# A hybrid layer's second attention: weighted values as quadrant products in two parts, and the second FFN's normalised rows on POOL

## The edit

The weighted values become products of 64 rows by 64 columns: a key block of 64 meets only the queries that may see it. They are computed in two parts: in part 0 the upper rows work on pair 0 and the lower on pair 1, in part 1 the other way round, and part 1 is issued in the next step, between the two pairs' scores. For this the tokens of attention b lie in the order of the blocks 0, 1, 3, 2, and the result is in two banks. The banks of other results move, and q and k have two banks. The scores are signalled pair by pair. DVE copies the values behind two maxima; ScalarE takes the exponentials of pair 0 in front of and between its copies. Between its two divisions POOL makes the second FFN's normalised rows, which DVE made.

```diff
+PLACES = QUERIES[0] + QUERIES[1]
+KEYS = (((0, 1),), ((0, 2),), ((0, 2), (3, 4)), ((0, 4),))
...
+    k = HALF * np.array(PLACES)[k // HALF] + k % HALF
...
+        turn_ps = (bank[0], jb)
+        later = wide[:, 3 * 512:4 * 512]
+        late = [[-HALF, 2], [1, HALF]]
...
-            def divide(b, j):
-                n = (b, j)
-                for x in range(2):
-                    pool.wait_ge(b_r, 2 * nth(n) + x + 1)
-                    for t in range(T):
-                        px = view(pb, p_at(n, x, 0, t), [[BLOCKS * P, 2], [1, (t + 1) * P]])
-                        last = nc.gpsimd.tensor_tensor(
-                            px, px, view(prec, m_at(n, x) + t * 2, [[1, 2], [0, (t + 1) * P]]), ALU.mult)
-                    last.then_inc(b_n, 1)
+            def divide(n, x):
+                pool.wait_ge(b_r, 2 * nth(n) + x + 1)
+                for t in range(T):
+                    px = view(pb, p_at(n, x, 0, t), [[BLOCKS * P, 2], [1, (t + 1) * P]])
+                    last = nc.gpsimd.tensor_tensor(
+                        px, px, view(prec, m_at(n, x) + t * 2, [[1, 2], [0, (t + 1) * P]]), ALU.mult)
+                last.then_inc(b_n, 1)
+
+            def norm_rows(k, g):
+
+                lo, n = GROUPS[k][g]
+                pool.wait_ge(f_rs, k * NG + g + 1)
+                for t in range(lo, lo + n):
+                    x = place_of(k, t) * D
+                    last = nc.gpsimd.tensor_scalar(pack[:, t * ROW:t * ROW + D], xres[:, x:x + D],
+                                                   fmv[:, 2 * t:2 * t + 1], rr[:, lo + n + t:lo + n + t + 1],
+                                                   ALU.subtract, ALU.mult)
+                last.then_inc(f_vh, 1)
 
             def step(b, j):
                 n = (b, j)
-                divide(b, j)
+                divide(n, 0)
+                g = due("powers", at(b, j - 1))
+                if g is not None:
+                    norm_rows(1, g)
+                divide(n, 1)
...
             def step(b, j):
                 n, n1 = (b, j), at(b, j + 1)
                 bv = b + j // 2
+                if ok(n1):
+                    exp_b(n1, 0, [0])
                 if ok(n):
                     copy_p(n, 0, 1)
                     copy_p(n, 0, 0)
                 if ok(n1):
-                    exp_b(n1, 0, [0])
+                    exp_b(n1, 0, [1])
                 if some(bv) and j != 1 or some(b) and j == 1:
                     copy_v(n, (j + 2) % STEPS)
                 if ok(n):
                     copy_p(n, 1, 1)
                 if ok(n1):
-                    exp_b(n1, 0, [1])
                     exp_b(n1, 1)
...
             def project_qk(n, x):
-                need(pe, b_qk, 2 * nth(n) + x)
+
+                if x == 0:
+                    if nth(n) > 2:
+                        pe.wait_ge(b_z, nth(n) - 2)
+                    else:
+                        need(pe, b_qk, 2 * nth(n) - 1)
+                else:
+                    need(pe, b_mx, 2 * nth(n))
+                    need(pe, b_qk, 2 * nth(n))
                 if n[1] == 0:
                     pe.wait_ge(b_xTs, n[0] + 1)
                 for i in range(2):
                     c = i * HB * DHB + (2 * n[1] + x) * P
-                    last = nc.tensor.matmul(jb[:, i * L:(i + 1) * L], wb[:, c:c + P], xnT[:, 0:L], start=True, stop=True)
+                    last = nc.tensor.matmul((bank[1], later)[x][:, i * L:(i + 1) * L], wb[:, c:c + P], xnT[:, 0:L],
+                                            start=True, stop=True)
                 last.then_inc(b_j, 1)
...
                     for half, q in enumerate(QUERIES[t]):
-                        for hh in range(2):
-                            rows, n = slice(hh * DHB, (hh + 1) * DHB), (q + 1) * HALF
-                            c = (2 * x + hh) * 512 + t * P
-                            last = nc.tensor.matmul(wide[half * HALF:(half + 1) * HALF, c:c + n],
-                                                    qk[rows, r + q * HALF:r + (q + 1) * HALF],
-                                                    qk[rows, r + L:r + L + n],
-                                                    start=t == 0, stop=t == T - 1, skip_group_check=True)
-                if x == 1:
-                    last.then_inc(b_s, 1)
+                        for lo, hi in KEYS[q]:
+                            for hh in range(2):
+                                rows, at_q = slice(hh * DHB, (hh + 1) * DHB), r + (t * 2 + half) * HALF
+                                c = (2 * x + hh) * 512 + t * P
+                                last = nc.tensor.matmul(
+                                    wide[half * HALF:(half + 1) * HALF, c + lo * HALF:c + hi * HALF],
+                                    qk[rows, at_q:at_q + HALF], qk[rows, r + L + lo * HALF:r + L + hi * HALF],
+                                    start=t == 0, stop=t == T - 1, skip_group_check=True)
+                last.then_inc(b_s, 1)
...
-            def values_b(n):
-                pe.wait_ge(b_pa, 3 * nth(n) + 3)
-                pe.wait_ge(b_pd, nth(n) + 1)
-                pe.wait_ge(b_v, least(nth(n) + 3, NB * STEPS))
-                need(pe, b_z, nth(n))
-                for x in range(2):
-                    for kt in range(T):
+            def values_b(n, part):
+
+                if part == 0:
+                    pe.wait_ge(b_pa, 3 * nth(n) + 3)
+                    pe.wait_ge(b_pd, nth(n) + 1)
+                    pe.wait_ge(b_v, least(nth(n) + 3, NB * STEPS))
+                    if ok(at(n[0], n[1] + 2)):
+                        pe.wait_ge(b_qk, 2 * nth(n) + 5)
+                    need(pe, b_z, nth(n))
+                else:
+                    pe.wait_ge(b_ph, nth(n) + 1)
+                for kt in range(T):
+                    for r in range(2):
+                        x, k, rows = r ^ part, QUERIES[kt][r], slice(r * HALF, (r + 1) * HALF)
                         for hh in range(2):
-                            c = (2 * x + hh) * BLOCKS * P + kt * 2 * P
+                            c = (2 * x + hh) * BLOCKS * P + kt * 2 * P + k % 2 * HALF
                             v = (kt * HB + 2 * (2 * n[1] + x) + hh) * DHB
-                            last = nc.tensor.matmul(bank[2][hh * DHB:(hh + 1) * DHB, x * L + kt * P:(x + 1) * L],
-                                                    vb[:, v:v + DHB], pT[:, c:c + L - kt * P], start=kt == 0,
-                                                    stop=kt == T - 1, skip_group_check=True)
-                last.then_inc(b_pv, 1)
+                            last = nc.tensor.matmul((bank[1], bank[2])[x][hh * DHB:(hh + 1) * DHB, k * HALF:L],
+                                                    vb[rows, v:v + DHB], pT[rows, c:c + L - k * HALF],
+                                                    start=kt == 0 and part == 0, stop=kt == T - 1 and part == 1,
+                                                    skip_group_check=True)
+                last.then_inc((b_ph, b_pv)[part], 1)
 
             def step(b, j):
                 n, n1, n2 = (b, j), at(b, j + 1), at(b, j + 2)
                 bv = b + j // 2
                 if ok(n1):
                     scores_b(n1, 0)
+                if ok(at(b, j - 1)):
+                    values_b(at(b, j - 1), 1)
+                if ok(n1):
                     scores_b(n1, 1)
...
-                    values_b(n)
+                    values_b(n, 0)
...
             def copy_z(n):
                 dve.wait_ge(b_pv, nth(n) + 1)
                 c = 2 * n[1] * L
-                nc.vector.tensor_copy(zT[:, c:c + 2 * L], bank[2][:]).then_inc(b_z, 1)
+                nc.vector.tensor_copy(zT[:, c:c + 2 * L], view(wide, 6 * 512, [[512, 2], [1, L]])).then_inc(b_z, 1)
...
             def step(b, j):
                 n, n1, n2 = (b, j), at(b, j + 1), at(b, j + 2)
                 bv = b + j // 2
+                if ok(n1):
+                    scored(n1, 0)
+                    for t in range(T):
+                        max_b(n1, 0, 0, t)
+                if ok(n):
+                    invert(n, 1)
                 if ok(at(b, j - 1)):
                     copy_z(at(b, j - 1))
-                if ok(n):
-                    invert(n, 1)
                 if ok(n1):
-                    scored(n1)
+                    for t in range(T):
+                        max_b(n1, 0, 1, t)
+                    scored(n1, 1)
                     for hh in range(2):
                         for t in range(T):
-                            max_b(n1, 0, hh, t)
+                            max_b(n1, 1, hh, t)
                 if ok(n2):
                     copy_qk(n2, 0)
-                if ok(n1):
-                    max_b(n1, 1, 0, 0)
-                    max_b(n1, 1, 0, 1)
-                    max_b(n1, 1, 1, 0)
+                g = due("powers", at(b, j - 1))
+                if g is not None:
+                    factors(1, g)
+                g = due("count", n)
```

(92 more changed lines are left out.)

## What the kernel has to compute

```python
x = L0_attn_a_x                                   # (8, 256, 128), float32
x = x + attn_a(layernorm(x))                      # 16 heads of 8, sparse mask
x = x + ffn(layernorm(x))                         # 8 experts, top 1, rows sorted by expert
x = x + attn_b(layernorm(x))
x = x + ffn(layernorm(x))

def attn_b(x):                                    # 16 heads of 64, L = 256
    K, Q, V = (einsum('bpd,ihd->biph', x, W) for W in (W_K, W_Q, W_V))
    scores = where(tril(ones((256, 256))), einsum('biph,biqh->biqp', K, Q), -1e10)
    attn = softmax(scores / sqrt(64))
    z = einsum('biph,biqp->biqh', V, attn)
    return einsum('bqf,df->bqd', flat(z), W_O)
```

## Where the time went without the edit

| what | value |
|---|---|
| time, median of 3 (lowest to highest) | 521.23 us (521.12 to 521.76) |
| time of the profiled execution | 525.47 us |
| its span in the profile | 523.7 us |
| busy in the whole span: PE, DVE, ACT, POOL | 433.5, 360.2, 264.8, 237.9 us |
| busy from 205 to 440 us: PE, DVE, ACT, POOL | about 232, 181, 164, 111 us |
| chain that ended last, share of PE | 62% |

### One profiled run, no edit

The page is one execution under the profiler, slowest core; times in us unless marked ns, Lnnn a source line. Parts: engine busy times, 40 slices in busy tenths (PEclk is TensorE's granted clock), DMA queues, the critical chain, the costliest instruction groups (busy, mean ns, idle before and its releaser), DMA issues.

```text
span 523.7 us, 11678 instructions
## 1 busy us (share of the span) xinstructions
PE 433.5 (83%) x3890; PEld 340.8 (65%) x3890; DVE 360.2 (69%) x1417; ACT 264.8 (51%) x928; POOL 237.9 (45%) x251
## 2 busy tenths in 40 slices
PE   2847989622999388999999999999999998439993
PEld 1324557522999346777787777777787787339992
DVE  6689996723656358867768688786878766446661
ACT  1641036500545127767758678576774857115450
POOL 6100789452445415533436335473455546314453
PEclk9997899555999879999999999999999999759997
DMA  8999930024655200000000000000000000136640
GB/s 313 363 393 421 420 144 0 32 91 121 200 172 160 63 29 1 3 1 1 3 1 3 2 2 11 12 22 1 2 12 11 22 1 22 42 101 199 199 139 5
DMA packets 22234, 48.98 MB, mean 94 GB/s; under 512 B 3328, under 2 KB 13574, under 8 KB 19744
## 3 DMA queue, kind: packets, MB, share of 16 engines
q1 hardware_dynamic: 18880, 40.86, 22.2%
q0 software_dynamic: 3296, 7.39, 4.5%
HBM read 24.99 MB, written 24.15 MB: 94 GB/s over the span
## 4 chain that ended last, share of the span: by engine, by line
PE 62%; DVE 13%; POOL 9%; issue 6%; DMA 4%; ACT 3%; another core or an unknown queue 2%; POOLq 0%; SPq 0%; DVEq 0%; ACTq 0%
PE ps L965 9%; PE ps L909 8%; PE ps L922 7%; PE ps L1040 7%; PE ps L1053 7%; PE ps L1007 6%; PE ps L972 4%; PE ps L982 4%; POOL sum L468 3%; POOL vT L531 2%; PE ps L755 2%; ACT vT L696 2%; DVE prod L1151 2%; POOL sum L476 1%
## 5 line engine op out<-in xcount | busy, mean ns | idle before, releaser
L531 POOL TENSOR_TENSOR vT<-vT,prec 128x256 f32<-128x256 f32 (+1 forms) x128 | 103.2, 827 | 128.3 <-DVE prec L1478 127.3
L696 ACT ACTIVATE vT<-vT,nmax 128x128 f32<-128x128 f32 (+1 forms) x256 | 113.4, 449 | 12.0 <-DVE nmax L1468 11.9
L1468 DVE CUSTOM_DVE_ANT_0 vT<-ps,cst 128x128 f32<-128x128 f32 (+1 forms) x256 | 77.5, 350 | 6.8 <-PE ps L1007 6.7
L704 ACT COPY prod<-ps 128x384 f32<-128x384 f32 x96 | 42.9, 482 | 60.5 <-PE ps L1040 60.5
L965 PE MATMUL ps<-xnT,wb 128*128 128x256 f32 x256 | 67.3, 386 | 1.4 <-DVE qk L1449 0.9
L1040 PEld LDWEIGHTS ps<-cst,vT 128*128 128x128 f32 x384 | 42.8, 141 | 30.2 <-issue 16.7
L1040 PE MATMUL ps<-cst,vT 128*128 128x128 f32 x384 | 54.5, 278 | 4.0 <-POOL vT L531 2.9
L1449 DVE COPY qk<-ps 128x512 f32<-128x512 f32 x64 | 43.4, 678 | 13.7 <-PE ps L965 13.5
L922 PE MATMUL ps<-w2s,pv 128*128 (+1 forms) x368 | 49.3, 277 | 1.4 <-ACT pv L669 0.8
L965 PEld LDWEIGHTS ps<-xnT,wb 128*128 128x128 f32 x256 | 44.5, 193 | 7.5 <-DVE qk L1449 2.4
L696 ACT ACTIVATION_READ_ACCUMULATOR vT<-vT,nmax 128x1 f32 x256 | 49.3, 192 | 0.0
(11 more groups left out here) (158 smaller groups left out, 794.6 us busy)
## 6 DMA issues: line engine op xcount, KB each, us to landing
sorted_in<-zero SPq DMA_DIRECT2D x1, 16512.0 KB, 64.8
pv<-in_w SPq DMA_DIRECT2D x30, 259.0 KB
pv<-sorted_in SPq DMA_DIRECT2D x46, 129.0 KB
wps<-in_w SPq DMA_DIRECT2D x1, 2072.0 KB, 9.5
w2s<-in_w SPq DMA_DIRECT2D x1, 2048.0 KB, 13.8
wb<-in_w_b SPq DMA_DIRECT2D x1, 1536.0 KB, 22.6
xres<-in_x SPq DMA_DIRECT2D x4, 256.0 KB, 4.1
xres<-in_bo_a POOLq DMA_DIRECT2D x2, 512.0 KB, 13.0
```

What stands on the lines that cost most here:

```text
L531: last = nc.gpsimd.tensor_tensor(px, px, view(prec, m_at(n, x) + t * 2, [[1, 2], [0, (t + 1) * P]]), ALU.mult)
L696: last = nc.scalar.activation(px, px, ACT.Exp, bias=nmax[:, m:m + 1], scale=-1.0, accum_out=psum[:, m:m + 1])
L704: nc.scalar.copy(pT[:, c:c + BLOCKS * P], bank[hh][:, 0:BLOCKS * P]).then_inc(b_pa, 1)
L1468: ins = nc.vector.tensor_tensor_reduce(out=pb[:, o:o + w], in0=wide[:, c:c + w], in1=cst[:, mask:mask + w], scale=-1.0, scalar=-MASKED * 2 ...
```

## Timing with the edit

Run time went up by 0.54%.

| what | before | changed |
|---|---|---|
| time, median of 12 (lowest to highest) | 521.17 us (519.96 to 523.35) | 524.59 us (521.41 to 527.92) |
| ratio, 95% interval | 1 | 1.0054 (1.0033 to 1.0075) |
| profiled execution, its span | 525.47, 523.7 us | 525.95, 524.0 us |
| start of attention b on TensorE | 183.85 us | 179.84 us |
| 31 steps, from the first step's values to the last step's | 245.43 us | 247.21 us |

A ratio of 1.0054 is 2.8 us of 521.2 us. The twelve executions of the changed kernel fall into two groups by their mean granted clock: five at 0.924 to 0.927 took 521.41 to 523.04 us, seven at 0.912 to 0.916 took 524.35 to 527.92 us, and the profiled one is of the seven. The median lies between the groups. The kernel before, measured again beside the experiments, had 0.918 to 0.927 and 519.95 to 523.00 us in 36 executions.

What follows compares the result with a forecast made beforehand. The prediction took attention b to be bound by TensorE, with the change adding a longer chain through ScalarE: +5 us from plain steps less 3 us saved elsewhere gave +2 us, 523.2 us, range 514 to 529 us.

Steps and rivals of the forecast that it cites:

- The values cost 1.21 instead of 1.45 us, TensorE's sum falls by 0.24 us a step: Attention b on TensorE: quadrants make a head pay for 640 columns instead of 768, bringing TensorE to about 6.5 us a step.
- ScalarE's exponentials ahead of the third copy of weights make part 0 of the values late, by a chain of 6.4 us; the plain step takes 7.0 us: Attention b, scores through ScalarE to values: 0.25 us more a step in about 20 of 32 steps, +5 us.
- Steps with an output projection or routing work hide the chain and keep the saving: Attention b's steps with such extra work: 12 x 0.24 = 3 us saved.
- The rows on POOL free DVE, which doesn't set the end: Second FFN's normalised rows, moved to POOL in attention b: relief for DVE only, with no gain or cost counted.
- The sum, +2 us, 523.2 us: Whole kernel: +5 us from the longer chain less 3 us saved; slower by over 0.2% was given 0.50.

## Looking back

### Why the sign and the size came out, and which step of the prediction missed

The main cause of the slowdown: the rows on POOL. Put into the kernel before by themselves they made it slower by 0.41% (0.24 to 0.58), 2.1 us, where the whole change costs 2.8 us. In the profiles the 31 steps of attention b, from the first step's values to the last step's, took 245.43 us before and 247.21 us changed; with the rows alone put back on DVE the changed kernel needs 244.95 us. POOL takes 11.0 / 14 = 0.79 us for a tile of rows that DVE did in 3.9 / 14 = 0.28 us of its time; DVE's row before, 215 to 440 us (count, busy us and mean ns):

```profile
L1281 DVE TENSOR_SCALAR pack<-xres,fmv,rr 128x128 f32<-128x128 f32 x14 | 3.9, 342 | 0.0
```

In three steps four of them, 3.14 us, stand between the two divisions, on the way to TensorE's second transposes. The second cause is that the saving of the quadrant products, which could have paid for this, was lost on ScalarE, whose new order takes the exponentials of the first pair in front of and between its copies of weights. Four variants of the changed kernel, as ratios to the kernel before:

| changed kernel with | rows on DVE | rows on POOL |
|---|---|---|
| ScalarE's old order | 0.9983 (0.9964 to 1.0002) | 1.0092 (1.0065 to 1.0119) |
| ScalarE's new order | 1.0030 (1.0013 to 1.0048) | 1.0054 (1.0033 to 1.0075) |

The quadrant products and their banks by themselves, with DVE's new order, are level with the kernel before. ScalarE's new order costs 0.0047 of that with the rows on DVE. With the rows on POOL its cost doesn't show: the old order has the higher ratio, though the intervals overlap and 1.7 us of its 31 steps are one clock drop (below). With the old order the reciprocals come later, POOL starts later, and TensorE waits 6.1 us for POOL against 3.3. So the two losses don't add up; taking the rows off the changed kernel gave back 0.0024 in time, with intervals that overlap, and 2.26 us of the 31 steps in the profile.

The clock is a third part, which no run separates from the change: the changed kernel's five executions at 0.924 to 0.927 average 522.0 us, its seven at 0.912 to 0.916 average 526.1 us.

Point by point:

- *The values cost 1.21 instead of 1.45 us, TensorE's sum falls by 0.24 us a step.* Right in kind, too small: the two parts take 0.59 + 0.55 = 1.14 us, and TensorE's own work fell from 6.75 to 6.38 us. On packing of small matmuls the Trainium skill, "TensorE: Matmul & The Clock Gate", Part 3, says that products on different tiles of the array run at the same time; these rows agree, since 32 matmul instructions on 64 rows each took 1.14 us where 16 on 128 rows took 1.45 us.
- *ScalarE's exponentials ahead of the third copy of weights make part 0 of the values late, by a chain of 6.4 us; the plain step takes 7.0 us.* Right: 6.25 us (303.76 to 310.01) and 6.84 us. The same order put into the kernel before took plain steps from 6.75 to 7.59 us and the time to 543.1 us, a ratio of 1.0433. But the term was mis-sized: a plain step lost 0.09 us, not 0.25; 0.3 to 0.4 us were lost only in steps with a little extra work, such as the transposes of the next sequence.
- *Steps with an output projection or routing work hide the chain and keep the saving.* Right where a step holds only an output projection: 10.43 to 10.15 us. Not so in the two such steps that also hold four rows on POOL, 11.69 to 11.65 and 11.99 us, nor in those with the transposes of the next sequence, 6.97 to 7.27 us.
- *The rows on POOL free DVE, which doesn't set the end.* This is the step that failed. Nothing was charged for POOL, although POOL's division is what the second transposes wait for: already in the kernel before TensorE stood 0.65 us for it in each of the three steps that got four rows, and with the rows alone added 1.80 to 1.92 us. With the rows on DVE the 31 steps take 244.95 us, 0.5 us less than before the change, not 5 - 3 = 2 us more: without POOL's rows the chain and the saving nearly cancel, and what the steps lost, 1.8 us, is the rows' 2.26 us less that.
- *The sum, +2 us, 523.2 us.* The time, 524.6 us, lies near, but out of other parts than those summed, and that is luck: a chain priced too high (0.25 instead of 0.09 us a plain step) stood in for the rows on POOL, priced at nothing, and for the clock.

The undoing of ScalarE's order alone was meant to bring 514 to 518 us and gave 526.0 us: with that wait gone, two others bound the steps that hold other work, the projection behind DVE's copy of the values (6.1 us in eight steps) and the transposes behind POOL (6.1 us in three). The copy is tight on both sides: moved from behind two maxima to behind four, it took the kernel to 528.6 us, and the projection then waited for it in nearly every step (28 times).

With both of these parts undone, ScalarE's order and the rows, the profile's 31 steps are 3.0 us shorter than before (242.40 against 245.43), but the time fell by about 0.9 us only. The same profiles show where the rest went. From attention b's first instruction on TensorE to the first step's values 18.79 us passed instead of 18.12. From the last step's values to TensorE's first work for the second FFN 8.52 us passed instead of 7.29, because the last values and the last projection took 1.82 and 2.05 us instead of 1.52 and 1.13. The two, here and then before:

```profile
442.46 1.82 PE L1087 MATMUL ps<-prod 64*64 64x256 f32 x32
445.17 2.05 PE L1020 MATMUL ps<-wob,prod 128*128 128x128 f32 x8 [0.88 <-DVE prod L1497]
```

```profile
447.40 1.52 PE L1053 MATMUL ps<-prod 128*64 128x256 f32 x16
449.79 1.13 PE L992 MATMUL ps<-wob,prod 128*128 128x128 f32 x8 [0.88 <-DVE prod L1454]
```

That leaves 1.1 us for all of attention b, near the measured 0.9. Open: why the first part took longer (18.79 us also with the rows alone, without quadrant products). With the rows alone undone the 31 steps are 0.5 us shorter, all of attention b is 0.9 us longer, and the time is 1.6 us longer. A bank of its own for the projection, so that it needn't wait for the copy, was not tried.

### What to carry to other kernels

When work moves to an engine with idle time, look at what stands behind it in that engine's list: half idle overall, POOL still sat between a division and the transposes that need it, and 3.14 us in each of three steps made up most of the loss in the steps. A short wait for that engine in the profile before, 0.65 us in these same steps, is the sign to look for. When a bound engine is relieved by a third of a microsecond a step, write out the longest chain through the other engines at the new period first; here ScalarE's new order left part 0 of the values 0.46 us late in a plain step, more than the 0.37 us saved. And an order that costs 4.3% in one arrangement costs 0.5% in another and shows no cost in a third, so test parts in pairs.

### What the hardware showed that was not expected

POOL took 785 to 806 ns for a tensor_scalar of 128x128 f32, and DVE 341 in the median for the same rows in the kernel before, so POOL needed 2.3 times as long. The Trainium skill, "GPSIMD Engine Reference", section 4.1 (Engine selection), puts two-input work at about twice DVE's time and one-input work at roughly line rate; with its one tensor input this operation disagrees, and the measurement decides. It is not the short tile alone: POOL's multiplication of two tensors of 128x256 took 613 ns in the mean, for twice the elements.

With ScalarE's old order and the rows on POOL, TensorE twice waited 2.07 us for POOL. After one of the waits the matmuls went on at half pace:

```profile
287.17 1.02 PE L1002 MATMUL ps<-wb,xnT 128*128 128x512 f32 x2
290.27 1.39 PE L1070 MATMUL ps<-cst,vT 128*128 128x128 f32 x6 [2.07 <-POOL vT L535]
291.45 1.91 PE L994 MATMUL ps<-xnT,wb 128*128 128x256 f32 x4
```

The granted clock, as a share of 2.4 GHz, was 0.62 from 290 to 292 us and 0.53 from 292 to 294, so mostly at the level of 1.2 GHz, and 1.00 again from 294. After the other wait, at 356.55 us, it stayed at 1.00, and the transposes took 0.87 us instead of 1.39. So an equal wait may cost a clock drop in one place and none in another.

At the end of attention b the changed profile shows the lower clock some microseconds sooner than the kernel before. Windows of 5 us (their length; PE, PEld, DVE, ACT, POOL busy; granted clock; DMA share, GB/s), changed, then before:

```profile
445.00:450.00 5.00, 3.45 (x40) 2.87 (x41) 2.28 (x12) 0.20 (x1) 1.97 (x3) 0.59 0.16 56
450.00:455.00 5.00, 1.60 (x8) 1.31 (x7) 2.06 (x13) 0.17 (x1) 1.04 (x1) 0.50 0.08 28
```

```profile
445.00:450.00 5.00, 3.58 (x38) 2.87 (x37) 3.03 (x15) 0.76 (x3) 2.92 (x4) 1.00 0.18 57
450.00:455.00 5.00, 1.23 (x10) 1.02 (x9) 2.37 (x13) 0.85 (x2) 2.18 (x3) 0.69 0.15 54
```

Ahead of it TensorE waited 1.57 us for DVE's one-hot rows (0.43 before), since that choice now stands behind DVE's copy of weights in the last step. The last values took 2.78 us and the last projection 2.04 us; where the clock held, in the profile with DVE's copy of the values behind four maxima, they took 1.64 and 1.13 us. That profile has quadrant products and the same wait of 1.57 us, so the wait alone doesn't decide it. The mean clock of all executions points the same way: the five kernels with quadrant products had 0.909 to 0.927, the three without them 0.918 to 0.928. What lowers it is open, and no run here isolates it.
